# A two-layer decoder on one core: zero rows up to full height, FIR filters on sixteen 32x32 tiles, five spreads of the expert shares in place of six, and a new order

**Profiler page.** One profiled execution on the slowest core, in us unless ns is written; L12 is line 12 of the kernel. 1 busy time (PEld: TensorE's weight loads), 2 busy tenths in 40 slices (PEclk: granted clock), 3 DMA queues, 4 the chain that ended last, 5 costly groups with the idle time before them and its releaser, 6 DMA issues.

```text
span 1004.1 us, 22014 instructions
## 1 busy us (share of the span) xinstructions
PE 932.3 (93%) x7958; PEld 593.9 (59%) x7958; DVE 742.6 (74%) x2882; ACT 650.3 (65%) x1474; POOL 334.5 (33%) x720
## 2 busy tenths in 40 slices
PE   6988899999986989999999999999977899999996
PEld 3877574644433556677876656665334555677674
DVE  3556789899899986866374797869999996665514
ACT  5699899866442236679898867765432356787653
POOL 4765342625022012736243331141340022342232
PEclk7999999999987799999999999999986999999998
DMA  9400002030453120100000000223443200000001
GB/s 308 175 2 1 1 1 52 2 83 14 95 128 75 43 70 17 44 22 12 1 12 1 11 11 1 53 60 94 90 97 76 57 21 22 2 11 1 12 1 32
DMA packets 77692, 45.44 MB, mean 45 GB/s; under 512 B 53008, under 2 KB 68880, under 8 KB 77328
## 3 DMA queue, kind: packets, MB, share of 16 engines
q1 hardware_dynamic: 77584, 44.04, 16.5%
HBM read 33.01 MB, written 11.01 MB: 44 GB/s over the span
## 4 chain that ended last, share of the span: by engine, by line
PE 57%; DVE 27%; ACT 8%; POOL 4%; issue 3%; DMA 0%; SPq 0%; POOLq 0%; ACTq 0%; DVEq 0%
PE psum L1101 7%; DVE pool L1588 5%; DVE sol_t L1593 5%; PE psum L558 5%; PE psum L1091 4%; PE psum L859 4%; PE psum L833 3%; PE psum L831 3%; PE psum L994 3%; DVE pool L1531 3%; PE psum L920 3%; PE psum L1085 2%; PE psum L1087 2%; ACT pool L1823 2%; PE psum L567 2%
## 5 line engine op out<-in xcount | busy, mean ns | idle before, releaser
L1809 ACT ACTIVATE pool<-psum 128x512 f32<-128x512 f32 x144 | 84.0, 595 | 64.4 <-PE psum L558 22.4
L2185 POOL TENSOR_SCALAR small<-small 128x4 f32<-128x4 f32 x88 | 22.2, 252 | 283.6 <-DVE small L1173 281.4
L1823 ACT ACTIVATE pool<-pool,small 128x128 f32<-128x128 f32 x224 | 91.5, 486 | 27.3 <-POOL small L2190 27.1
L558 PE MATMUL psum<-sb_const,pool 128*128 128x128 f32 x672 | 100.9, 283 | 6.4 <-ACT pool L1823 2.9
L920 PE MATMUL psum<-pool,firw 128*32 128x512 f32 (+7 forms) x960 | 103.2, 571 | 0.0
L558 PEld LDWEIGHTS psum<-sb_const,pool 128*128 128x128 f32 x672 | 79.3, 145 | 37.9 <-issue 22.3
L2188 POOL TENSOR_TENSOR small<-small,minus_half 128x4 f32<-128x4 f32 x88 | 92.2, 1048 | 7.3
L994 PE MATMUL psum<-pool,sb_l1a 128*128 128x512 f32 x192 | 88.6, 612 | 0.0
L1101 PEld LDWEIGHTS psum<-sb_l1f,pool 128*128 128x128 f32 x640 | 77.2, 192 | 11.3 <-issue 9.5
L1101 PE MATMUL psum<-sb_l1f,pool 128*128 128x128 f32 x640 | 82.8, 278 | 0.0
L1404 DVE TENSOR_TENSOR pool<-pool,psum 128x512 f32<-128x512 f32 x80 | 52.4, 682 | 37.8 <-ACT pool L2095 16.2
(11 more groups left out here) (429 smaller groups left out, 2139.5 us busy)
## 6 DMA issues: line engine op xcount, KB each, us to landing
pool<-scratch_kk SPq DMA_DIRECT2D x18, 256.0 KB, 3.8
pool<-in_cF SPq DMA_DIRECT2D x16, 256.0 KB, 3.1
scratch_kk<-pool SPq DMA_DIRECT2D x10, 256.0 KB, 2.6
pool<-in_xF SPq DMA_DIRECT2D x8, 256.0 KB, 6.2
pool<-in_x SPq DMA_DIRECT2D x8, 256.0 KB, 7.0
scratch_xt<-pool SPq DMA_DIRECT2D x8, 256.0 KB, 2.0
pool<-scratch_xt SPq DMA_DIRECT2D x8, 256.0 KB, 3.2
scratch_kk<-pool SPq DMA_DIRECT2D x32, 64.0 KB, 1.9
```

The source lines that it names most:

```text
L558: m = e.transpose(f.ap[:, part(b)], src[:, part(b)], ident)
L1809: e.activation(slot(g, i), f.ap, ACT.Copy).then_inc(f.emptied, 1)
L1823: m = e.activation(dst[:, part(b)], src[:, part(b)], ACT.Identity, bias=v["nm"][:, b:b + 1], scale=v["r"][:, b:b + 1])
```

**Starting point.**

| | us |
|---|---|
| median of 3 runs | 1006.61 |
| lowest and highest | 1004.99, 1006.76 |
| span of the profiled execution | 1004.1 |
| busy: PE | 932.3 |
| busy: DVE (VectorE) | 742.6 |
| busy: ACT (ScalarE) | 650.3 |
| busy: POOL (GpSimd) | 334.5 |

**Computes.**

```python
# layer 0, mixture: eight experts of inner width 64, one shared expert of inner width 256
out = jnp.einsum('te,teh->th', global_w[:, :E_DYN], y_dyn)
out = out + jnp.einsum('tf,tfh->th', global_w[:, E_DYN:], y_sh)
# layer 1, attention: four causal depthwise FIR filters on v, a router over five paths
paths = [_fir(v_direct, f) for f in (fir_w3, fir_w7, fir_w15, fir_w31)] + [delta_out]
router_in = jnp.concatenate([hidden_states] + [p.reshape(B, L, H * DV) for p in paths], axis=-1)
hmid = jax.nn.gelu(router_in @ router_W1 + router_b1, approximate=False)
probs = jax.nn.softmax(((hmid @ router_W2 + router_b2).reshape(B, L, H, 5)) / tau[:, None], axis=-1)
ctx = sum((probs[..., i:i + 1] * paths[i] for i in range(5)))
```

**Modification.** It does these things:

- FIR: a row of v's copies is now 4 x channel + shift, so that each 32 rows hold four shifts of eight channels. A matmul takes 32 rows and 32 columns (four filters of eight channels): for each of eight shifts by four tokens there are sixteen, one for each row strip `r` and channel block `c`, and strip `r` writes bank `r`. 128 matmuls of a group (256 instructions) are one step with four banks. A slot 3+r now holds all four filters of eight channels of each head.
- Mixing follows that layout: one multiplication of 128x512 for each slot with shares that change every eight elements, an addition of halves on VectorE and one on POOL, and one more addition in `b_ac`; the two additions of k = 2 and 3 become one. `rw1`'s rows are put into the new order by the load: `l1a` is 18 DMAs in place of one.
- `firw` is made in two steps (`s_w`, `s_b2`) with a matmul that reorders the taps. `b_ez` is one multiplication of 48 columns by a column of zeros and ones.
- Zero rows: the parts of the shares, the spread and the biases get 128 rows, zero where there was nothing; `with_bias` is one matmul of 512 columns. POOL zeroes four tiles at the start.
- The spread k = 4 serves both k = 4 and k = 5; its bank is empty after the second.
- `ORDER` is a new list throughout, and with it all banks.

```diff
-for _name in ("b_kk", "b_at"):
+for _name in ("b_kk", "b_at", "b_fir"):
     BANKS[_name, 0] = [(f"h{_k}", (_name, 0)) for _k in range(NH)]
...
+BANKS["f_e", 4] = [("s", ("f_e", 5))]
...
-                e.dma_start(vsh[32 * s:32 * s + 32, :, s:],
-                            kept.rearrange("(c p) m -> p c m", c=4)[:, :, 0:GT - s]).then_inc(sem(f"shifted{a}"), 16)
+                e.dma_start(vsh[s:P:4, :, s:], by_row[:, :, 0:GT - s]).then_inc(sem(f"shifted{a}"), 16)
...
-        for p_ in ("l1a", "l0f"):
-            load(p_)
+        rw1 = cols["l1a"]["rw1"][0]
+        load("l1a", 0, rw1 + 256)
+        load("l1a", rw1 + 5 * 256)
+        for c in range(4):
+            for f in range(4):
+                src = dram["l1a"][32 * c:32 * c + 32, rw1 + (1 + f) * 256:rw1 + (2 + f) * 256].rearrange("(r u) m -> u r m", r=4)
+                dst = wt("l1a", "rw1", 256, 1024).rearrange("p (r m) -> p r m", r=4)
+                e.dma_start(dst[32 * c + 8 * f:32 * c + 8 * f + 8], src).then_inc(sem("ld_l1a"), 16)
+        load("l0f")
...
-            for b in range(GB):
-                e.matmul(f.ap[:, part(b)], bias_pick[0:12, i:i + 1].to_broadcast([12, P]), bias_parts[0:12, :],
-                         start=b == 0, stop=False)
+            e.matmul(b4(f.ap), bias_pick[:, i:i + 1].to_broadcast([P, P]), rep_b(bias_parts[:, :]), start=True, stop=False)
...
         def f_e(g, k):
+            if k == 5:
+                return
...
-            e.matmul(f.ap, expert[0:27, part(k)], expert_shares[g % 2], start=True, stop=True).then_inc(f.filled, 1)
+            e.matmul(f.ap, expert[:, part(k)], expert_shares[g % 2], start=True, stop=True).then_inc(f.filled, 1)
...
-            f = begin("b_fir", g, "s", k)
+            heads_f = [begin("b_fir", g, f"h{r}") for r in range(4)]
             vsh = slot(g, 8, 4).rearrange("p (c b t) -> p c b t", c=4, b=GB)
-            kgs = [kg for ff, kg in FIR_GROUPS if ff == k]
-            for n, kg in enumerate(kgs):
-                for c in range(4):
-                    col = FIR_GROUPS.index((k, kg)) * 4 + c
-                    m = e.matmul(b4(f.ap)[32 * c:32 * c + 32, :, 4 * kg:], firw[:, col, :],
-                                 vsh[:, c, :, 0:P - 4 * kg], start=n == 0, stop=n == len(kgs) - 1)
-            m.then_inc(f.filled, 1)
+            for kg in range(NKG):
+                for r in range(4):
+                    r_ = slice(32 * r, 32 * r + 32)
+                    for c in range(4):
+                        m = e.matmul(b4(heads_f[r].ap)[32 * c:32 * c + 32, :, 4 * kg:], firw[r_, kg, c, :],
+                                     vsh[r_, c, :, 0:P - 4 * kg], start=kg == 0, stop=kg == NKG - 1)
+                    if kg == NKG - 1:
+                        m.then_inc(heads_f[r].filled, 1)
...
+            e.memset(firw[:, :, :, :], 0.0).then_inc(*o.link())
+            o.settle()
+            for n, k_ in enumerate(FIRS):
+                first, kgs = FIR_GROUPS.index((n, 0)), (k_ + 3) // 4
+                e.tensor_tensor(firw[:, 0:kgs, :, 8 * n:8 * n + 8], taps_by_row[:, first:first + kgs, :].unsqueeze(3).to_broadcast([P, kgs, 4, 8]),
+                                eye8[:, :].unsqueeze(1).unsqueeze(2).to_broadcast([P, kgs, 4, 8]), ALU.mult)
...
-            e.tensor_tensor(hd(p), hd(f.ap), rep(w3[:, :, k], DH), ALU.mult).then_inc(f.emptied, 1)
-            if k >= 2:
+            e.tensor_tensor(slot(g, 3 + k).rearrange("p (q f u) -> p q f u", f=4, u=8),
+                            f.ap.rearrange("p (q f u) -> p q f u", f=4, u=8), share, ALU.mult).then_inc(f.emptied, 1)
+            if k == 3:
                 got(f)
-                o.settle()
-                e.tensor_tensor(slot(g, 11), slot(g, 11), p, ALU.add).then_inc(*o.link())
+                got(fill("b_mx", g, "s", 2))
+                low, high = halves(g, 5)
+                e.tensor_tensor(low, low, high, ALU.add).then_inc(*o.link())
...
-            e.tensor_tensor(acc, acc, slot(g, 3), ALU.add).then_inc(sem("o_summed"), 1)
+            p = slot(g, 3, 4).rearrange("p (r q f u) -> p r q f u", q=NP, f=4, u=8)
+            e.tensor_tensor(slot(g, 12).rearrange("p (q r u) -> p r q u", r=4, u=8), p[:, :, :, 0, :], p[:, :, :, 1, :], ALU.add).then_inc(*o.link())
+            o.settle()
+            e.tensor_tensor(acc, acc, slot(g, 12), ALU.add).then_inc(sem("o_summed"), 1)
...
-            for s in range(1, 4):
-                settle()
-                e.memset(vsh[32 * s:32 * s + 32, :, :, 0:s], 0.0).then_inc(*mark("edge_zeroed", 3 * g + s))
+            e.tensor_tensor(cells, cells, shift_col[:, 0:3].unsqueeze(1).to_broadcast([P, NP, 3]), ALU.mult).then_inc(
+                *mark("edge_zeroed", g + 1))
```

More of the change, by code:

```diff
@@ L53 @@
[L53 to L57, removed]
@@ L73 @@
[L73 to L77, removed]
@@ L78 @@
[L78 to L82, removed]
@@ new lines @@
+b_lg/1 b_p.2/3 b_oF/2 b_lt/1 y_q/0 b_u.3/3 b_at/3 y_sc/0 a_y/4 b_w/1 y_ex/0 b_us/3 b_mx.0-3/1 b_r.0/2 b_ac/1 b_r.1/2
+y_pT/0 b_o/3 b_ms/1 b_lg/2 a_ga/4 a_km/4 b_oT/3 b_on/1 c_v/4 a_s0/4 b_oF/3 b_lt/2 y_pv/0 b_w/2 y_v/1 b_mx.0/2 b_nF/1
+b_r.0/3 y_na/0 a_kt/4 b_mx.1-2/2 y_k/1 b_wo/1 b_mx.3/2 b_na/1 a_load/5 b_r.1/3 b_ac/2 a_err/4 y_tr/1 g_tr/0 b_ms/2 a_y/5
+y_q/1 g_b0/0 g_h.0/0 y_sc/1 a_ga/5 b_lg/3 g_h.1/0 b_on/2 a_dots/4 a_km/5 b_lt/3 a_s0/5 y_ex/1 b_w/3 g_h.2/0 y_v/2 b_nF/2
+g_b1/0 a_c/4 b_mx.0/3 g_d.0/0 g_h.3/0 y_pT/1 g_d.1/0 a_s1/4 g_b2/0 b_mx.1/3 b_wo/2 f_load/6 a_out/4 g_h.4/0 y_pv/1
@@ new lines @@
+b_oT/7 b_lt/6 y_pv/4 b_oF/7 b_w/6 b_mx.0-1/6 y_na/4 b_mx.2/6 b_na/5 b_mx.3/6 b_r.0/7 g_tr/4 b_r.1/7 b_ac/6 g_b0/4 b_ms/6
+b_lg/7 y_tr/5 b_lt/7 g_h.0/4 b_on/6 y_k/6 y_q/5 g_b1/4 g_h.1/4 y_sc/5 g_lg/4 g_h.2/4 b_w/7 g_b2/4 g_d.0/4 b_mx.0/7
+y_ex/5 b_nF/6 b_mx.1/7 g_d.1/4 g_wd/4 y_pT/5 g_b3.0/4 y_pv/5 g_h.3/4 b_mx.2/7 b_wo/6 g_b3.1/4 g_h.4/4 b_mx.3/7 g_d.2/4
+g_h.5/4 b_na/6 g_d.3-4/4 b_ac/7 g_e0/4 b_ms/7 g_d.5/4 y_v/6 y_tr/6 b_on/7 y_na/5 g_b4/4 g_tr/5 y_q/6 g_h.0/5 y_sc/6
+b_nF/7 g_h.1/5 y_ex/6 b_wo/7 g_d.0/5 g_h.2/5 g_d.1/5 y_v/7 g_h.3/5 b_na/7 g_b0/5 g_d.2/5 g_b5/4 g_h.6-7/4 y_tr/7 y_pT/6
@@ L374, in landed @@
         for p_ in parts:
-            own.wait_ge(sem("ld_" + p_), 16)
+            own.wait_ge(sem("ld_" + p_), 16 * (18 if p_ == "l1a" else 1))
     CHUNKED = {"diagonals": 4, "triangles": 6, "inverses": 8, "turned": 12}
@@ L642, in s_b1, with s_w @@
             m.then_inc(f.filled, 1)
+        def s_w(g, k):
+            landed(o, "const", "once_l1")
+            f = begin("s_w", g)
+            o.wait_ge(sem("rows_by_shift"), 1)
+            e.matmul(f.ap[:, 0:4 * nfg], t_["rows_by_shift"], wt("once_l1", "fir"), start=True, stop=True).then_inc(f.filled, 1)
         def a_y(g, k):
@@ L2019, in b_fir @@
         def b_fir(g, k):
-            evacuate("b_fir", g, 3 + k, k)
+            for r in range(4):
+                f = full("b_fir", g, f"h{r}")
+                e.activation(slot(g, 3 + r), f.ap, ACT.Copy).then_inc(f.emptied, 1)
         def b_kk(g, k):
@@ L2310, in gpsimd @@
         steps = dict(a_y=a_y, a_dots=a_dots, f_mu=f_mu, f_gl=f_gl, b_ez=b_ez, b_qn=b_qn, b_mx=b_mx, b_ms=b_ms, g_wd=g_wd)
-        for i, (ap, value) in enumerate(((half[:, :], -0.5), (inv_half[:, :], 0.5), (carry[:, 0, :], 0.0), (minus_one[:, :], -1.0))):
+        for i, (ap, value) in enumerate(((half[:, :], -0.5), (inv_half[:, :], 0.5), (carry[:, 0, :], 0.0), (minus_one[:, :], -1.0),
+                                         *((small[i_]["top"], 0.0) for i_ in range(NA)))):
             settle()
```

251 lines of the change are left out of this document (147 added, 104 removed).

**Outcome.** Change in run time: -2.3%.

The changed kernel takes 980.96 us (median of 4 runs, 980.12 to 984.34) where the kernel before takes 1005.98 (4 runs): a ratio of 0.9768, 95% interval 0.9744 to 0.9792. By the medians that is 25 us faster, by the ratio 23; it is 8 us above the 973 that was forecast, inside the range. The forecast's direction and size hold; its parts don't, as the experiments show. One of the six runs of experiment 9 (1059.11 us) fell in a slower state of the chip and is left out of that experiment's figures.

The account below looks back on a forecast made before the run. PE was taken as the bound from 360 to 700 and from 830 us on, DVE in the solve stages. Savings of 29.8, less 3.5 of costs, plus 6 for the order made 32.3; forecast 973 us, range 945 to 998.

Parts of the forecast that it names:

- full height and the shared spread, old order: Biases and spreads on PE, all stages: no drains from changes of height and fewer spreads; 11.4 us saved on the path.
- FIR, mixing, copies, loads, old order: FIR's savings from 180 to 830 us, less 3.5 us for mixing, copies and loads; 14.9 us saved.
- the new order, on the parts: Solves begin earlier and PE's late stage begins inside DVE's; 6 us taken, ceiling 39.5, no row pricing it.
- if sixteen tiles run together as four do, a group costs 6.3: FIR on PE: 6.3 us a group in place of 12.2, near 50 us in all.
- a wave half as long again: Rival on FIR: starts or weight loads make a group cost 9.4 us; 983 us in all, chance 0.10.
- FIR's 7.5% of the chain is 13.5 us, 51% of it 6.9: Solve stage from 180 to 360 us: FIR's share of the chain of waits shrinks by 6.9 us.
- DVE within 10 of 742.6: Sign over the whole span: DVE's busy time stays within 10 us of 742.6.
- The full-PE stage: Stage after 460 us, where PE is always busy: shorter by some 15 us.
- Waves of eight: Rival on FIR: sixteen tiles take two waves' time, FIR costs what it did; 996 us, chance 0.11.
- at two it only ends the gain: FIR: waves twice as long as now only end the gain; slower from waves some 2.4 times as long.
- DVE holds: Rival on both solve stages: nothing shortens there and the order gives nothing; 991 us, chance 0.20.
- the forecast's last sign of being wrong: Solve stages: the forecast is wrong if idle time there grows by all that PE saves.

Follow-up runs that it names:

- experiment 9: Changed kernel with FIR rounds for two row strips at a time, eight matmuls a round, sixteen rounds; 1043.94 us, 1.0395 of the kernel before.
- experiment 1: All parts of the change, steps in the order of the kernel before; 1006.19 us, 1.003 of the kernel before.
- experiment 6: All parts in the old order, but zero rows and shared fifth spread undone, so FIR's savings alone are left; 1015.91 us, 1.0127 of the kernel before.
- experiment 2: Kernel before with only the new order, four FIR steps one after another and no `s_w`; 1027.77 us, 1.0231 of the kernel before.
- experiment 3: Changed kernel with biases again four matmuls of 12 rows, shares of 27 rows and the sixth spread back; 997.34 us, 0.993 of the kernel before.
- experiment 4: Changed kernel with the sixteen matmuls of a FIR round reordered, row strips changing fastest; 982.89 us, 0.9783 of the kernel before.
- experiment 10: Changed kernel with FIR rounds of row strips 2 and 3 listed one round behind strips 0 and 1; 985.69 us, 0.9803 of the kernel before.

**Why the prediction was right, and where its steps failed.**

**The sum of the parts.** Ratios turned into us at 1005, from experiments 1 and 6 and the result:

| term | forecast, us | measured, us |
|---|---|---|
| full height and the shared spread, old order | -11.4 | -10 |
| FIR, mixing, copies, loads, old order | -14.9 | +13 |
| the new order, on the parts | -6 | -26 |
| all | -32.3 | -23 |

The forecast of the first row is 1.0 + 0.6 + 0.4 + 2.7 + 3.7 + 3.0, that of the second 6.9 + 8.5 + 3 - 3.5. A measured row is uncertain by some 4 us. That the sum came within 8 us of the forecast time is luck: FIR is 28 us worse than its term and the order 20 better.

What a part is worth hangs on the list. In the new one, by experiments 2 and 3, the order alone is +23, FIR with its mixing, copies and loads -30 (from 1.0231 to 0.993), and full height with the shared spread -16 (from 0.993 to 0.9768). So FIR alone costs 13 us (old list) and the list alone 23; together they gain 7 (experiment 3). Neither pays without the other.

**Full height held.** The 0.09 in and 0.1 out that the earlier trace rows gave are what a change of height costs, the bias's neighbour shows it gone, and undoing it costs 10 or 16 us by the order around it. The rule of the Trainium skill, TensorEngine Tiling (Array Packing), Key Properties, that the mode's change drains TensorE, agrees with these runs.

**The FIR step failed twice.** Its size: "if sixteen tiles run together as four do, a group costs 6.3" measured 8.7, the term that was mis-sized. At full clock a fill takes 7.44 from first to last start with a tail of some 0.5, 7.9 in all. Sixteen do run together: the first sixteen start within 0.113 us. But from the second round on they start some 16.5 ns apart and, in most rounds, behind a gap of about 0.19 us in which no further weights go in; the last tile starts its last matmul 1.6 us behind what eight tiles show (7.44 against 5.8). Experiments 4 and 10 leave the cause open: neither the order in a round nor a skew removes it. Most of the rest of the 8.7 is half clock in three fills of 9.0 to 9.8 from first to last start. The rival of a wave half as long again, 9.4 us, named what fits (starts and weight loads that cost time which four tiles don't show), at about twice the size. The Trainium skill, TensorE: Matmul & The Clock Gate, Measured speedup vs the span model, gives the 10.6 for sixteen tiles from which that wave was estimated; the trace shows 7.9 at full clock, half way from 6.3 to 9.4.

Its place: "FIR's 7.5% of the chain is 13.5 us, 51% of it 6.9" cut every piece of the chain by the same share. But there the chain held the long filter's steps of two groups and 0.99 us of short ones, and the long steps don't shrink: 6.26 becomes 7.3 to 10.3, now for each of four groups, with copies of 1.58 behind group 1's. In the old order FIR's chain grows from 13.5 to 34 us. The merged step is on that path as a whole; what it saves lies in the pieces that were hidden. Whether the longer block, the clock of the fourth fill (10.28 us, granted 0.74) or the four banks brought the fills of groups 2 and 3 onto the chain wasn't tried apart.

**The order was mis-sized**, 6 for 26. The bound was there: the forecast named a ceiling of 39.5 and took 6 for want of a row. The stretch from 182 us to the end of group 3's solve, in the kernel before, with all parts in the old order, and changed:

```profile
182.00:354.00 172.00, 152.23 (x1682) 76.20 (x1680) 157.40 (x597) 87.11 (x201) 46.70 (x76) 0.89 0.28 64
```

```profile
182.00:362.20 180.20, 137.46 (x2208) 82.74 (x2210) 156.25 (x594) 86.07 (x198) 46.42 (x69) 0.86 0.24 61
```

```profile
182.00:343.40 161.40, 128.61 (x2104) 78.13 (x2107) 145.21 (x573) 82.12 (x185) 45.08 (x66) 0.88 0.27 69
```

The old list turns 14.8 us less of PE into 8.2 us more of time. The new list gets PE's and DVE's work out of the stretch: DVE has 12 us less to do in it. Its chain holds two FIR fills in place of four:

```profile
by line: DVE sol_t L1647 10.4%; PE psum L949 9.9%; DVE pool L1642 9.9%; PE psum L1024 8.1%; issue 4.9%; DVE pool L1585 4.9%; DVE small L1199 3.8%; DVE pool L1674 3.1%; PE psum L889 2.9%; DVE pool L1456 2.7%; DVE pool L1628 2.4%; DVE pool L1
...
198.81 7.94 PE psum L949 x240
...
269.59 8.04 PE psum L949 x228
```

Which of the list's many moves bring it, or the banks that are dealt by it, wasn't tried apart, beyond the two halves.

**DVE within 10 of 742.6** failed by 5, and this too is the order's: DVE is busy for 739.1 with all parts in the old list, 729.9 with the new list alone. The new one weaves two solves, or a solve and other work. DVE's timeline in the changed kernel, then before:

```profile
697.67 0.35 DVE L1642 TENSOR_TENSOR pool<-pool,sol_t 128x96 f32<-128x96 f32 x2
697.95 0.38 DVE L1647 TENSOR_TENSOR sol_t<-pool 128x91 f32<-128x91 f32 x2
698.25 0.25 DVE L1642 TENSOR_TENSOR pool<-pool,sol_t 128x91 f32<-128x91 f32 x1
```

```profile
735.08 0.30 DVE L1588 TENSOR_TENSOR pool<-pool,sol_t 128x133 f32<-128x133 f32 x1
735.41 0.29 DVE L1593 TENSOR_TENSOR sol_t<-pool 128x126 f32<-128x126 f32 x1
735.74 0.29 DVE L1588 TENSOR_TENSOR pool<-pool,sol_t 128x126 f32<-128x126 f32 x1
```

Operations of one solve wait for each other and start some 0.03 us behind the end of the last (0.33 from start to start); of two solves one starts before the other has ended, and four start from 697.67 on before the fifth does at 698.25, 0.15 apart in the mean (two of the four are smaller). Counted in the trace, a solve's operation and its neighbour on DVE overlap 319 times, 25.7 us in all, where before it is 169 times and 13.9 us: 12 of the 15.2 us that DVE lost. What of this is time saved wasn't tried apart.

**The rest.** The full-PE stage, from the last sum of group 3's paths to group 4's solve, is 10.1 us shorter (238.0 to 227.9) for the forecast's 15. Eighteen loads cost 0 for 1. For the copies of FIR's banks PE waits 0.6 us in the new order and 2.8 in the old, for 2. PE under 880 was missed by 7, all of it FIR's, which is 20 above its 50.

**The rivals.** Waves of eight were priced at 996 (the forecast's own terms, 11 and 2, make 994; and half of the way from 973 to 936 would be 955, where 945 stands), and eight tiles at a time take 1044: "at two it only ends the gain" was wrong, since in the new list nearly all of what PE does counts and a long fill can stay at half clock. "DVE holds" is not what the changed kernel shows, where the stretch to the end of group 3's solve shrinks from 172.0 to 161.4 us. But the forecast's last sign of being wrong, that PE's idle time grows by all it saves, is what the old order comes to, over the whole span: 41.1 us of 41.6.

**What to carry to other kernels.**

- A step that is merged from several can stand on the chain as a whole, as it did here. Cost it against the pieces that were on the chain, not against the sum of all.
- Where each engine walks a list written by hand, work that leaves an engine is worth what the list lets through: here the same edits gave +3 us in the old list and -23 in a new one, and the new list alone +23. Price a change with its list, and a list with its change.
- In a chain of small dependent VectorE operations, weave two chains: here four of them started in 0.58 us, where one chain alone started one every 0.33.

**What had not been expected of the hardware.**

- Sixteen 32x32 tiles of fp32 lag where eight don't: 7.44 us for eight rounds of sixteen, 5.8 for eight rounds of eight.
- The granted clock can stay at 0.50 (1.2 GHz) through 20 us in which PE is busy without a gap, with eight tiles at work (experiment 9, 700 to 720), while a fill of sixteen that starts at 0.50 (725.8 in the changed kernel) sees 0.95, most of it at 2.4 GHz, between 730 and 740. Ahead of the first, PE had stood idle for 3.1 us, up to 693.18; ahead of the second it was busy for 6.2 us of the 15.8 from 710 on.
- A VectorE operation that needs nothing of its predecessor starts some 0.08 us before that one's end, as the median of the 319 overlaps has it.
